# Second layer's keys in one buffer on two partition ranges, queries in both, and the last quarter of the keys read back in two parts

## The chip, the cores and the metric

One core of one Trainium2 chip runs the whole program as one launch. The metric is the device time of an execution in microseconds (us); three executions were timed and their median is what counts. Engines are named as in the profile: PE is TensorE, DVE is VectorE, ACT is ScalarE, POOL is GpSimd, SP is SyncE, which here issues every DMA.

## What is computed

Two transformer layers over 2048 tokens of 128 channels, both with a layer norm in front and a residual sum behind. The first layer is windowed grouped-query attention (16 query heads of 64, 4 key heads) plus a ternary-weight feed-forward. The second layer is the one that the change touches:

```python
x_proj = (x @ w_in.T + b_in).reshape(b, l, h, -1)      # h = 16 heads
q, k, v = jnp.split(x_proj, 3, axis=-1)                # 8 channels a head
att = softmax(einsum('blhd,bmhd->blmh', q, k) * scale, axis=2)   # every key: 2048
opt = einsum('blmh,blhd->blhd', att, v)                # = v times the sum of att
return opt @ w_out.T + b_out
```

beside it a mixture of 8 experts of which one is chosen for the whole sequence (its index comes from the mean over all tokens), with a hidden layer of 512.

## The kernel before

Tokens go in T = 16 tiles of 128. After a prologue (weights, norms, transposes; up to about 55 us) the first layer runs tile by tile in a software pipeline: `step(t, u)` on each engine holds the work of tile t and the lagging parts of tiles t-1 and t-2. The last of these lagging parts is the projection for the second layer: PE makes q, k and v of tile t-2, ACT and POOL split q and k into three bfloat16 parts each (`parts`; the last writer is L417 on POOL, which signals `split_ready`), and SP writes the parts to DRAM with `write_parts`: one DMA for the keys (scr_k, L258) and three for the queries (scr_q, L261). The six products of parts that matter are stacked on partitions, 6 times 8 channels, so a score of one head is one matmul with ROWS = 48 contraction rows.

Keys come back in quarters of 512 tokens (`read_keys`, L270, three DMAs each). Quarters 0 to 2 go to `kst`. Quarter 3 goes to `kst3`, which is the memory of `xqf`, an array of the first layer; so its read waits until the first layer is through with it (`q_done`, `ffx_ready`), and stands behind everything else on SP. The queries of one tile (`qst`, in the memory of `xnT`) come back in two halves of 8 heads (`read_q`, L286).

The second layer goes through the 16 tiles one after the other, for each tile 36 turns in a fixed order (`TURNS`). 32 turns are halves of a head: 1024 keys of one head. PE writes them into two of the eight PSUM banks with two matmuls of 512 columns (`score_half`, L1205); DVE takes their maximum (L855); ACT takes the exponential in place with a running sum (L578). The PSUM holds four such pairs of banks, so PE can start a turn when ACT has finished the turn four before it. First come the 16 heads against keys 0 to 1023, then the 16 heads against keys 1024 to 2047. The other four turns, at positions 14, 20, 26 and 32, use a pair of banks for other work:

- A (14): PE transposes the softmax factors of the tile before (L1284) and makes half of the expert's hidden layer (L1296); ACT applies relu (L668), DVE multiplies v by the factors (L980).
- C (20) and D (32): the expert's second matmuls (L1305), added by DVE (L997).
- B (26): the output projection of the tile before (L1289) and the other half of the hidden layer (L1296); relu on ACT, the sum on DVE (L988).

Eight turns of tile 0 are run early, between the last parts of the first layer (`early`). Turn A of tile 0 waits on PE for the four DMAs of the expert's weights and biases (`exp_in`; the last one is the bias into `outb`), and the first turn of the second 1024 keys of tile 0 waits for quarter 3 of the keys. The order of SP's DMAs is the order of the code.

Of the kernel before, what the change touches and what calls it, by code (L numbers as in the profile page):

```python
# [6 lines left out]
BF16 = mybir.dt.bfloat16  # L7
# [6 lines left out]
P = 128  # L14
# [4 lines left out]
H1, D1 = 16, 8  # L19
# [29 lines left out]
def two_layers(nc, x, wq, wk, wv, wo, q_norm_w, k_norm_w, ffn_w, ln_gamma, ln_beta,  # L49
# [6 lines left out]
    with ExitStack() as ctx:  # L56
# [67 lines left out]
        vT = sb("vT", [P, S])  # L124
        rem = sb("rem", [P, 2, 2, P])
        parts = sb("parts", [P, 2, 3, 2, P], BF16)
        kst = sb("kst", [ROWS, 3, H1, QUART], BF16)
        fT = sb("fT", [P, 6, NS * H1])
        frep = sb("frep", [P, P])
        lnm = sb("lnm", [P, T, NS * H1])  # L130
# [9 lines left out]
        prod = yTs[:, 1]  # L140
        xsc = sp[:, 1].rearrange("p (u t k) c -> p u t k c", u=2, k=2)

        kst3 = xqf[:].rearrange("p a b -> p (a b)").bitcast(BF16).rearrange("p (h n) -> p h n", h=H1)
        qst = xnT[:, 0:S].bitcast(BF16).rearrange("p (h n) -> p h n", n=P)[:, 0:H1, :]
        w1e = xkT[:, 0:FF]
        w2e = xkT[:, FF:2 * FF].rearrange("p (f c) -> p f c", f=FC)
        hT = xkT[:, 2 * FF:3 * FF].rearrange("p (f c) -> p f c", f=FC)
# [29 lines left out]
        p1_ready, rem_ready, p2_ready, split_ready = (  # L177
            sem("p1_ready"), sem("rem_ready"), sem("p2_ready"), sem("split_ready"))
        scr_w = [sem("scr_w0"), sem("scr_w1")]
        kst_in = {0: sem("kst_in0"), 3: sem("kst_in3")}  # L180
        ffx_step = sem("ffx_step")
        gate_step, gate_pe, exp_in = sem("gate_step"), sem("gate_pe"), sem("exp_in")
        q_in = [sem("q_in0"), sem("q_in1")]
# [33 lines left out]
        @block.sync  # L217
        def _(sp_):
            xv = x.rearrange("a (c t p) d -> (a c) p t d", c=NQ, p=P)
            r_of = lambda r: slice(r * HD, (r + 1) * HD)  # L220
            wqv = wq.rearrange("(cph r j d) c -> r d cph j c", cph=2, r=2, j=4)
            wov = wo.rearrange("o (cph r j d) -> o cph r j d", cph=2, r=2, j=4)
            qnv = q_norm_w.rearrange("(cph r j d) -> cph r j d", cph=2, r=2, j=4)

            def load_x(c):
                sp_.dma_start(xs[:, c * TQ:(c + 1) * TQ, :], xv[c]).then_inc(x_in[c], 16)

            load_x(0)
            for cph in (0, 1):
                for r in (0, 1):  # L230
                    sp_.dma_start(wq_nat[r_of(r), cph * 4:cph * 4 + 4, :], wqv[r, :, cph]).then_inc(wa_in, 16)
            sp_.dma_start(w_kv[:, 0:2, :], wk.rearrange("(a p) c -> p a c", p=P)).then_inc(wa_in, 16)
            sp_.dma_start(w_kv[:, 2:4, :], wv.rearrange("(a p) c -> p a c", p=P)).then_inc(wa_in, 16)
            for cph in (0, 1):
                for r in (0, 1):
                    sp_.dma_start(rows[cph * 4:cph * 4 + 4, r_of(r)], qnv[cph, r]).then_inc(wa_in, 16)
            sp_.dma_start(rows[8:10, :], k_norm_w.rearrange("(a p) -> a p", p=P)).then_inc(wa_in, 16)
            sp_.dma_start(rows[10:11, :], ln_gamma.unsqueeze(0)).then_inc(wa_in, 16)
            sp_.dma_start(rows[11:12, :], ln_beta.unsqueeze(0)).then_inc(wa_in, 16)
            for c in range(1, NQ):  # L240
                load_x(c)
            for cph in (0, 1):
                for r in (0, 1):
                    sp_.dma_start(wo_nat[:, cph * 4:cph * 4 + 4, r, :], wov[:, cph, r]).then_inc(wb_in, 16)
            sp_.dma_start(w_nat[:, 0:3, :], w_in.rearrange("(a p) c -> p a c", p=P)).then_inc(wb_in, 16)
            sp_.dma_start(w_nat[:, 3, :], w_out).then_inc(wb_in, 16)
            sp_.dma_start(tern[:], ffn_w).then_inc(wb_in, 16)
            sp_.dma_start(bin_nat[:], b_in.unsqueeze(0)).then_inc(wb_in, 16)
            sp_.dma_start(outb[:, 0, :], b_out.unsqueeze(0).broadcast_to([P, C])).then_inc(wb_in, 16)
            sp_.dma_start(wr_s[:], Wr).then_inc(wb_in, 16)  # L250
            sp_.dma_start(br_s[:], br.unsqueeze(0)).then_inc(wb_in, 16)
            sp_.dma_start(biasm[:], alibi).then_inc(bias_in, 16)

            def write_parts(t, u):


                sp_.wait_ge(split_ready, t + 1)
                sp_.dma_start(scr_k[:, :, tok(t)].rearrange("j p n -> p j n"),  # L258
                              parts[:, u, :, 1, :]).then_inc(scr_w[u], 16)
                for i, (a, n) in enumerate(((0, 3), (3, 2), (5, 1))):  # L260
                    sp_.dma_start(scr_q[a:a + n, :, tok(t)].rearrange("j p n -> p j n"),  # L261
                                  parts[:, u, i:i + 1, 0, :].broadcast_to([P, n, P])).then_inc(scr_w[u], 16)

            def read_keys(q, dst, signal):

                for u in (0, 1):
                    sp_.wait_ge(scr_w[u], (q * (TQ // 2) + TQ // 2) * 64)
                src = scr_k.rearrange("j (d h) n -> (j d) h n", h=H1)
                for a, n in ((0, 3), (3, 2), (5, 1)):
                    sp_.dma_start(dst[a * D1:(a + n) * D1], src[0:n * D1, :, bass.ds(q * QUART, QUART)]  # L270
                                  ).then_inc(signal, 16)

            with sp_.Fori(0, NQ - 1) as q:
                for j in range(TQ):
                    write_parts(q * TQ + j, j % 2)
                read_keys(q, kst[:, bass.ds(q, 1)].rearrange("p a h n -> p (a h) n"), kst_in[0])
            write_parts(T - 4, 0)

            qsrc = scr_q.rearrange("j (d h) n -> (j d) h n", h=H1)
            sp_.wait_ge(win_ready, T)

            def read_q(t, g):
                hs = slice(g * 8, g * 8 + 8)
                sp_.dma_start(qst[0:ROWS, hs, :], qsrc[:, hs, tok(t)]).then_inc(q_in[g], 16)  # L286


            sp_.wait_ge(scr_w[0], (T // 2 - 1) * 64)
            read_q(0, 0)  # L290
            read_q(0, 1)
            write_parts(T - 3, 1)
            write_parts(T - 2, 0)

            sp_.wait_ge(kv_done, T)
            sp_.wait_ge(gate_step, 4)
            e = sp_.value_load(gidx[0:1, 0:1], min_val=0, max_val=EXPERTS - 1)
            sp_.dma_start(w1e, W1[bass.ds(e, 1)].rearrange("e c f -> (e c) f")).then_inc(exp_in, 16)
            sp_.dma_start(c1T[:], b1[bass.ds(e, 1), :].rearrange("e (p f) -> p (e f)", f=FC)).then_inc(exp_in, 16)
            write_parts(T - 1, 1)  # L300
            sp_.dma_start(w2e, W2[bass.ds(e, 1)].rearrange("e (p f) c -> p (e f) c", f=FC)).then_inc(exp_in, 16)
            sp_.dma_start(outb[:, 1, :], b2[bass.ds(e, 1), :].broadcast_to([P, C])).then_inc(exp_in, 16)


            sp_.wait_ge(q_done, T)
            sp_.wait_ge(ffx_ready, T)
            read_keys(NQ - 1, kst3[0:ROWS], kst_in[3])
            ov = out.rearrange("a (t p) d -> (a t) p d", p=P)
            with sp_.Fori(1, T) as t:

                sp_.wait_ge(l_scores, t * NC - H1 // 2)
                read_q(t, 0)
                sp_.wait_ge(l_scores, t * NC)
                read_q(t, 1)
                sp_.wait_ge(o_ready, t)
                sp_.dma_start(ov[bass.ds(t - 1, 1)].rearrange("a p d -> p (a d)"),
                              x1[:, bass.ds(t - 1, 1), :].rearrange("p a d -> p (a d)")).then_inc(stored, 16)
            sp_.wait_ge(o_ready, T)
            sp_.dma_start(ov[T - 1], x1[:, T - 1, :]).then_inc(stored, 16)
            sp_.wait_ge(stored, 16 * T)  # L320
# [704 lines left out]
        def _(pe):  # L1025
# [174 lines left out]
            def score_half(turn, b):  # L1200
                h, c = turn
                for n in range(2):
                    q = 2 * c + n
                    rhs = kst[:, q, h, :] if q < 3 else kst3[0:ROWS, h, :]
                    last = pe.matmul(ps[:, b + n, :], qst[0:ROWS, h, :], rhs, start=True, stop=True)  # L1205
                last.then_inc(l_scores, 1)

            def early(t, step_, *ns):

                if isinstance(t, int) and t == step_:  # L1210
                    for n in ns:
                        if n == 0:
                            pe.wait_ge(bias_added, 2 * T)
                            pe.wait_ge(q_in[0], 16)
                            pe.wait_ge(kst_in[0], 16 * 3 * (NQ - 1))
                        if n >= 2:
                            pe.wait_ge(l_slots, n - 1)
                        score_half(TURNS[n], 2 * (n % 2))
# [115 lines left out]
            def attend(t, first, lagged):  # L1334
                for p, turn in enumerate(TURNS):
# [4 lines left out]
                    if isinstance(turn, tuple):  # L1340
                        h, c = turn
                        if h % 8 == 0 and c == 0:
                            pe.wait_ge(q_in[h // 8], (t + 1) * 16)
                        if first and h == 0:
                            pe.wait_ge(kst_in[3], 48)
                        score_half(turn, b)

                    if turn == "A" and first:
# [59 lines left out]
```

## Time and profile before

| what | us |
|---|---|
| median of 3 runs | 907.21 (906.97 to 907.85) |
| span of the profiled execution, first to last instruction | 907.1 |
| what lies around the span, median less span | 0.1 |
| first layer with its prologue, up to the first early turn | 0 to 255 |
| passage to the second layer | 255 to 299 |
| second layer, steady | 299 to 900 |
| busy: DVE, PE, ACT | 818.4, 813.0, 795.6 |

No time of the profiled execution other than its span is given. Busy shares are averages over stages with different limits, and a busy PE is not a PE at its peak, since each matmul is listed with its whole latency while the next one already runs; so the stretches are read one by one, by what ended the idle time of each engine there.

### The profile page before, as it was taken

Reading aid. Unit: us, or ns where it says so; the run is one execution under the profiler, and the core shown is the slowest. Engines: PE = TensorE matmul, PEld = TensorE weight load, DVE = VectorE, ACT = ScalarE, POOL = GpSimd, SP = SyncE. Lnnn points to the kernel's source line nnn. Section 1 sums busy time; section 2 is a strip of 40 time slices with the busy share of each in tenths; the row PEclk is TensorE's granted clock in tenths of the full one; section 3 lists DMA queues with packets and bytes.
Section 4 is the critical chain, followed back from the end, with each engine's and each line's share of the span. In section 5 each row is a group of like instructions: output and inputs, shape, how many; then the busy total and the mean of one; then the engine's idle time right before and its main releaser. Section 6 shows DMA issues by size and latency. Waiting matters only on the chain.

```text
span 907.1 us, 13693 instructions
## 1 busy us (share of the span) xinstructions
PE 813.0 (90%) x3255; PEld 344.4 (38%) x3255; DVE 818.4 (90%) x1161; ACT 795.6 (88%) x1868; POOL 185.9 (20%) x243
## 2 busy tenths in 40 slices
PE   5667999999976899999999999999999999999996
PEld 4556788778852222213122222212213122222212
DVE  6764999999986799999999999999999999999996
ACT  3883788777875799999999999999999999999996
POOL 4412554455442010110101101010110101101010
PEclk9997999999995555555555555555555555555555
DMA  6000113131314000000000000000000000000000
GB/s 169 1 1 1 28 27 48 26 61 26 48 35 84 8 5 12 0 12 7 4 12 0 12 7 4 7 4 12 0 12 7 4 12 0 12 7 4 12 0 6
DMA packets 45391, 16.69 MB, mean 18 GB/s; under 512 B 35383, under 2 KB 44988, under 8 KB 45244
## 3 DMA queue, kind: packets, MB, share of 16 engines
q1 hardware_dynamic: 45372, 16.47, 8.7%
q8 instruction: 8, 0.13, 0.1%
q14 instruction: 11, 0.09, 0.0%
HBM read 10.70 MB, written 5.77 MB: 18 GB/s over the span
## 4 chain that ended last, share of the span: by engine, by line
ACT 38%; issue 26%; PE 24%; DVE 7%; DMA 2%; SPq 1%; ACTq 1%; POOL 1%; DVEq 0%; POOLq 0%
ACT ps L578 24%; PE ps L1205 9%; ACT sp L560 9%; DVE lnm L855 5%; PE ps L1305 2%; PE ps L1182 2%; PE ps L1165 2%; PE ps L1153 2%; PE ps L1296 2%; PE ps L1289 1%; DMA xqf<-scr_k 1%; ACT pTs L475 1%; PE ps L1134 1%; ACT xkT L668 1%; PE ps L1197 1%
## 5 line engine op out<-in xcount | busy, mean ns | idle before, releaser
L855 DVE TENSOR_REDUCE lnm<-ps 128x1024 f32 (+1 forms) x512 | 587.1, 1214 | 29.1 <-PE ps L1205 24.9
L578 ACT ACTIVATE ps<-ps,lnm 128x1024 f32<-128x1024 f32 x512 | 556.9, 1088 | 26.3 <-DVE lnm L855 24.0
L1205 PE MATMUL ps<-kst,xnT 48*128 48x512 bf16 x768 | 411.4, 614 | 33.4 <-ACT ps L578 7.7
L1205 PEld LDWEIGHTS ps<-kst,xnT 48*128 48x128 bf16 x768 | 64.4, 108 | 390.9 <-ACT ps L578 347.6
L1205 PE MATMUL ps<-xqf,xnT 48*128 48x512 bf16 x256 | 161.3, 630 | 0.0
L444 POOL TENSOR_TENSOR fT<-fT,lnm 128x32 f32<-128x32 f32 x16 | 3.9, 246 | 490.0 <-ACT ps L578 490.0
L560 ACT ACTIVATE sp<-sp,z 128x128 f32<-128x128 f32 x256 | 99.0, 395 | 1.9 <-DVE z L834 1.7
L578 ACT ACTIVATION_READ_ACCUMULATOR ps<-ps,lnm (+1 forms) x512 | 99.5, 194 | 0.0
L405 POOL TENSOR_TENSOR sp<-sp,z 128x512 f32<-128x512 f32 x64 | 65.3, 1041 | 115.5 <-DVE z L843 115.5
L560 ACT ACTIVATION_READ_ACCUMULATOR sp<-sp,z 128x1 f32 x256 | 49.7, 194 | 0.0
L1134 PE MATMUL ps<-xqf,wqT 128*128 (+1 forms) x256 | 35.5, 296 | 10.8 <-POOL win L374 10.4
L1182 PE MATMUL ps<-pTs,vs 128*64 128x256 f32 x256 | 34.7, 390 | 10.3 <-ACT pTs L475 10.1
L341 POOL TENSOR_TENSOR fT<-fT,cst 128x16 f32<-128x16 f32 x15 | 43.6, 2908 | 1.2
L818 DVE TENSOR_TENSOR sp<-ps,biasm 128x512 f32<-128x512 f32 x64 | 41.0, 683 | 1.7 <-PE ps L1153 1.3
L1305 PEld LDWEIGHTS ps<-xkT 128*128 128x128 f32 x128 | 29.7, 323 | 31.8 <-ACT ps L578 31.0
L1305 PE MATMUL ps<-xkT 128*128 128x128 f32 x128 | 39.1, 461 | 2.9
L1296 PE MATMUL ps<-xn1T,xkT 128*128 (+1 forms) x128 | 36.8, 442 | 3.0 <-DMA outb<-in_L_ffn_b 3.0
L834 DVE TENSOR_REDUCE z<-sp 128x8 f32<-128x1024 f32 x32 | 38.7, 1210 | 0.1
L1134 PEld LDWEIGHTS ps<-xqf,wqT 128*128 128x128 f32 x256 | 32.6, 207 | 13.8 <-POOL win L374 10.9
L1153 PE MATMUL ps<-ks,qs 64*128 64x128 f32 x512 | 36.9, 284 | 0.7 <-DVE ks L888 0.3
L1205 PEld LDWEIGHTS ps<-xqf,xnT 48*128 48x128 bf16 x256 | 31.7, 124 | 13.8 <-issue 11.7
L1165 PE MATMUL ps<-ident,sp 128*128 128x128 f32 x256 | 35.9, 283 | 0.3 <-ACT xkT L475 0.3
(160 smaller groups left out, 723.2 us busy)
## 6 DMA issues: line engine op xcount, KB each, us to landing
xnT<-scr_q SPq DMA_DIRECT2D x32, 96.0 KB, 2.2
scr_k<-parts SPq DMA_DIRECT2D x16, 96.0 KB, 1.9
scr_q<-parts SPq DMA_DIRECT2D x16, 96.0 KB, 1.9
kst<-scr_k SPq DMA_DIRECT2D x3, 384.0 KB
xs<-in_L_attn_x SPq DMA_DIRECT2D x4, 256.0 KB, 3.1
biasm<-in_alibi SPq DMA_DIRECT2D x1, 1024.0 KB, 5.6
scr_q<-parts SPq DMA_DIRECT2D x16, 64.0 KB, 1.7
out<-x SPq DMA_DIRECT2D x16, 64.0 KB, 1.6
```

The source lines that it names most:

```text
L341: return pool.tensor_tensor(o, i, cst[:, col:col + 1].broadcast_to([P, n]), ALU.pow)
L405: pool.tensor_tensor(sp[:, u, hs, :], sp[:, u, hs, :], z0[:, u, 2, hs].unsqueeze(2).broadcast_to([P, 4, P]), ALU.mult).then_inc(probs_read ...
L560: last = act.activation(sp[:, u, s, :], sp[:, u, s, :], ACT.Exp, bias=z0[:, u, 0, s:s + 1], accum_out=z0[:, u, 1, s:s + 1])
L578: act.activation(bank(b, 2), bank(b, 2), ACT.Exp, bias=col(lnm), accum_out=col(lz)).then_inc(l_slots, 1)
L855: dve.tensor_reduce(lnm[:, bass.ds(t, 1), i:i + 1].rearrange("p a b -> p (a b)"), bank(b, 2), AX.X, ALU.max, negate=True).then_inc(l_max, 1)
L1134: last = pe.matmul(qv[:, j // 4, j % 4 // 2, j % 2], wqT[:, j, :], xqT[:, tok(t)], start=True, stop=True)
L1153: last = pe.matmul(ps[:, 2 * h + r, (2 * b + a) * P:(2 * b + a + 1) * P], qs[rr, u, 4 * h + 2 * a + b, :], ks[rr, u, h, b, :], start=True, ...
L1165: last = pe.transpose(ps[:, 4 + r, s * P:(s + 1) * P], sp[:, u, 8 * h + 4 * r + s, :], ident[:])
L1182: last = pe.matmul(ps[r * HD:(r + 1) * HD, 6, b * 256:(b + 1) * 256], vs[:, u, b, g * HD:(g + 1) * HD], pTs[:, h, 4 * r + 2 * b:4 * r + 2 ...
L1205: last = pe.matmul(ps[:, b + n, :], qst[0:ROWS, h, :], rhs, start=True, stop=True)
L1296: last = pe.matmul(ps[:, 2 * (AT["AB"[g]] % BUFS), n * P:(n + 1) * P], w1e[:, f:FF:FC], xn1T[:, tok(t)], start=True, stop=True)
L1305: last = pe.matmul(ps[:, 2 * (AT["CD"[g]] % BUFS), 0:C], hT[:, f, :], w2e[:, f, :], start=(n == 0), stop=(n == 1))
```

## The change

`kst` gets 128 partitions and two slots: quarters 0 and 2 lie on partitions 0 to 47, quarters 1 and 3 on partitions 64 to 111, quarter q in slot q // 2. `qst` becomes a buffer of its own and holds the queries twice, on the same two ranges; each read of queries is two DMAs. The two matmuls of a turn then take their operands from different partition ranges. No operand of the second layer lies in the first layer's memory any more. On SP the loop over the first three quarters is written out, the first queries are read right behind quarter 2, `write_parts` is split into keys and queries, and quarter 3 is read in two parts: its first three tiles as soon as they are written, its last tile behind that tile's key write, ahead of that tile's query writes and of the last two DMAs of the expert.

```diff
-        kst = sb("kst", [ROWS, 3, H1, QUART], BF16)
+        kst = sb("kst", [P, 2, H1, QUART], BF16)
+        qst = sb("qst", [P, H1, P], BF16)
...
-            with sp_.Fori(0, NQ - 1) as q:
+            for q in range(NQ - 1):
                 for j in range(TQ):
-                    write_parts(q * TQ + j, j % 2)
-                read_keys(q, kst[:, bass.ds(q, 1)].rearrange("p a h n -> p (a h) n"), kst_in[0])
-            write_parts(T - 4, 0)
+                    write_keys(q * TQ + j, j % 2, scr_w[j % 2])
+                    write_queries(q * TQ + j, j % 2)
+                for u in (0, 1):
+                    sp_.wait_ge(scr_w[u], (q + 1) * (TQ // 2) * 64)
+                read_keys(q * TQ, TQ, kst_in)
...
-            sp_.wait_ge(win_ready, T)
 
             def read_q(t, g):
                 hs = slice(g * 8, g * 8 + 8)
-                sp_.dma_start(qst[0:ROWS, hs, :], qsrc[:, hs, tok(t)]).then_inc(q_in[g], 16)
-
-
-            sp_.wait_ge(scr_w[0], (T // 2 - 1) * 64)
+                for r in (0, 1):
+                    sp_.dma_start(qst[64 * r:64 * r + ROWS, hs, :], qsrc[:, hs, tok(t)]).then_inc(q_in[g], 16)
+
             read_q(0, 0)
             read_q(0, 1)
-            write_parts(T - 3, 1)
-            write_parts(T - 2, 0)
+            for t in range(T - 4, T - 1):
+                write_keys(t, t % 2, scr_w[t % 2])
+                write_queries(t, t % 2)
+            sp_.wait_ge(scr_w[0], (T // 2) * 64)
+            sp_.wait_ge(scr_w[1], (T // 2 - 1) * 64)
+            read_keys(T - TQ, TQ - 1, kst_tail)
 
             sp_.wait_ge(kv_done, T)
             sp_.wait_ge(gate_step, 4)
...
-            write_parts(T - 1, 1)
+            write_keys(T - 1, 1, scr_tail)
+            sp_.wait_ge(scr_tail, 16)
+            read_keys(T - 1, 1, kst_tail)
+            write_queries(T - 1, 1)
...
-            sp_.wait_ge(q_done, T)
-            sp_.wait_ge(ffx_ready, T)
-            read_keys(NQ - 1, kst3[0:ROWS], kst_in[3])
+            sp_.wait_ge(scr_w[1], (T // 2) * 64 - 16)
...
                 for n in range(2):
-                    q = 2 * c + n
-                    rhs = kst[:, q, h, :] if q < 3 else kst3[0:ROWS, h, :]
-                    last = pe.matmul(ps[:, b + n, :], qst[0:ROWS, h, :], rhs, start=True, stop=True)
+                    rows = slice(64 * n, 64 * n + ROWS)
+                    last = pe.matmul(ps[:, b + n, :], qst[rows, h, :], kst[rows, c, h, :], start=True, stop=True)
```

The waits on `q_in`, `kst_in` and `kst_tail` on PE count accordingly.

## Rows read from the trace of the kernel before

**Rows 1.** Page: granted TensorE clock in 40 slices of the span, tenths of full speed.

```profile
PEclk9997999999995555555555555555555555555555
```

**Rows 2.** Waits, 318 to 902 us: who waited for whom, us in total, times, longest.

```profile
DVE lnm L855 <- PE ps L1205: 15.4, 30, 0.6
ACT ps L578 <- DVE lnm L855: 15.0, 45, 0.4
```

**Rows 3.** Timeline around turns B and C: start, us, instruction, idle before and releaser.

```profile
462.92 0.60 PE L1205 MATMUL ps<-kst,xnT 48*128 48x512 bf16 x1
...
463.20 0.28 DVE L988 TENSOR_TENSOR x<-x,ps 128x128 f32 x1
...
463.32 0.63 PE L1205 MATMUL ps<-xqf,xnT 48*128 48x512 bf16 x1
...
464.08 5.75 DVE L855 TENSOR_REDUCE lnm<-ps 128x1024 f32 x5 [0.60 <-PE ps L1205]
...
469.75 0.28 DVE L997 TENSOR_TENSOR x<-x,ps 128x128 f32 x1
...
470.15 5.75 DVE L855 TENSOR_REDUCE lnm<-ps 128x1024 f32 x5
```

**Rows 4.** Timeline around turn A of the next tile.

```profile
489.00 2.57 PE L1205 MATMUL ps<-kst,xnT 48*128 48x512 bf16 x5
489.48 0.27 DVE L980 TENSOR_TENSOR optT<-vT,ps 128x128 f32<-128x128 f32 x1
...
490.17 5.75 DVE L855 TENSOR_REDUCE lnm<-ps 128x1024 f32 x5 [0.42 <-PE ps L1205]
```

**Rows 5.** Groups of PE by line and form, 100 to 250 us: busy us, mean ns, idle.

```profile
L1153 PE MATMUL ps<-ks,qs 64*128 64x128 f32 x368 | 26.7, 284 | 0.4
...
L1134 PE MATMUL ps<-xqf,wqT 128*128 x192 | 24.6, 281 | 0.0
```

**Rows 6.** Timeline of the passage to the second layer.

```profile
255.02 1.03 PE L1205 MATMUL ps<-kst,xnT 48*128 48x512 bf16 x4
...
269.05 1.22 DVE L855 TENSOR_REDUCE lnm<-ps 128x1 f32<-128x1024 f32 x1 [0.71 <-PE ps L1205]
...
272.67 1.75 SPq L261 DMA_DIRECT2D scr_q<-parts  x3
...
280.23 1.22 DVE L855 TENSOR_REDUCE lnm<-ps 128x1 f32<-128x1024 f32 x1 [0.36 <-PE ps L1205]
...
283.44 0.40 SPq L258 DMA_DIRECT2D scr_k<-parts  x1
...
283.88 1.58 SPq L261 DMA_DIRECT2D scr_q<-parts  x3
```

**Rows 7.** Timeline of the passage, from the expert's last DMA on.

```profile
286.12 0.35 SPq L302 DMA_DIRECT2D outb<-in_L_ffn_b  x1
...
286.69 2.37 SPq L270 DMA_DIRECT2D xqf<-scr_k  x3
...
290.33 1.27 PE L1296 MATMUL ps<-xn1T,xkT 128*128 128x128 f32 x4 [2.96 <-DMA outb<-in_L_ffn_b]
...
292.61 2.36 DVE L855 TENSOR_REDUCE lnm<-ps 128x1 f32<-128x1024 f32 x2 [3.04 <-PE ps L1205]
...
298.42 0.58 PE L1205 MATMUL ps<-kst,xnT 48*128 48x512 bf16 x1 [5.00 <-DMA xqf<-scr_k]
...
299.47 3.48 DVE L855 TENSOR_REDUCE lnm<-ps 128x1 f32<-128x1024 f32 x3 [4.50 <-PE ps L1205]
```

**Rows 8.** Page: DMA issues, KB each, median us from issue to landing.

```profile
xnT<-scr_q SPq DMA_DIRECT2D x32, 96.0 KB, 2.2
scr_k<-parts SPq DMA_DIRECT2D x16, 96.0 KB, 1.9
```

**Rows 9.** DMA view, 187 to 198 us in 40 slices: GB/s, one quarter's read-back.

```profile
GB/s 106 0 0 0 0 0 0 0 0 164 235 272 182 194 179 145 71 71 56 52 60 60 48 48 60 82 104 112 104 89 63 67 56 75 89 74 19 11 7 7
```

**Rows 10.** DMA view, 251 to 255.5 us in 40 slices: GB/s, both query reads.

```profile
GB/s 110 2 143 142 7 0 0 0 0 0 0 0 0 0 0 0 0 89 182 228 207 130 123 203 230 200 107 46 5 0 0 0 0 0 0 0 0 0 0 0
```

More of the change, by code:

```diff
@@ L141, in two_layers @@
         xsc = sp[:, 1].rearrange("p (u t k) c -> p u t k c", u=2, k=2)
-        kst3 = xqf[:].rearrange("p a b -> p (a b)").bitcast(BF16).rearrange("p (h n) -> p h n", h=H1)
-        qst = xnT[:, 0:S].bitcast(BF16).rearrange("p (h n) -> p h n", n=P)[:, 0:H1, :]
         w1e = xkT[:, 0:FF]
@@ L179, in two_layers @@
         scr_w = [sem("scr_w0"), sem("scr_w1")]
-        kst_in = {0: sem("kst_in0"), 3: sem("kst_in3")}
+        kst_in, kst_tail, scr_tail = sem("kst_in"), sem("kst_tail"), sem("scr_tail")
         ffx_step = sem("ffx_step")
@@ L252, in _, with write_keys, write_queries @@
             sp_.dma_start(biasm[:], alibi).then_inc(bias_in, 16)
-            def write_parts(t, u):
+            def write_keys(t, u, signal):
                 sp_.wait_ge(split_ready, t + 1)
                 sp_.dma_start(scr_k[:, :, tok(t)].rearrange("j p n -> p j n"),
-                              parts[:, u, :, 1, :]).then_inc(scr_w[u], 16)
+                              parts[:, u, :, 1, :]).then_inc(signal, 16)
+            def write_queries(t, u):
                 for i, (a, n) in enumerate(((0, 3), (3, 2), (5, 1))):
@@ L262, in write_parts, with read_keys @@
                                   parts[:, u, i:i + 1, 0, :].broadcast_to([P, n, P])).then_inc(scr_w[u], 16)
-            def read_keys(q, dst, signal):
-                for u in (0, 1):
-                    sp_.wait_ge(scr_w[u], (q * (TQ // 2) + TQ // 2) * 64)
+            def read_keys(t0, n_tiles, signal):
+                q = t0 // TQ
+                r0, cols = (q % 2) * 64, slice((t0 - q * TQ) * P, (t0 - q * TQ + n_tiles) * P)
                 src = scr_k.rearrange("j (d h) n -> (j d) h n", h=H1)
@@ L269, in read_keys @@
                 for a, n in ((0, 3), (3, 2), (5, 1)):
-                    sp_.dma_start(dst[a * D1:(a + n) * D1], src[0:n * D1, :, bass.ds(q * QUART, QUART)]
-                                  ).then_inc(signal, 16)
-            with sp_.Fori(0, NQ - 1) as q:
+                    sp_.dma_start(kst[r0 + a * D1:r0 + (a + n) * D1, q // 2, :, cols],
+                                  src[0:n * D1, :, t0 * P:(t0 + n_tiles) * P]).then_inc(signal, 16)
+            for q in range(NQ - 1):
                 for j in range(TQ):
-                    write_parts(q * TQ + j, j % 2)
-                read_keys(q, kst[:, bass.ds(q, 1)].rearrange("p a h n -> p (a h) n"), kst_in[0])
@@ L1213, in early @@
                             pe.wait_ge(bias_added, 2 * T)
-                            pe.wait_ge(q_in[0], 16)
-                            pe.wait_ge(kst_in[0], 16 * 3 * (NQ - 1))
+                            pe.wait_ge(q_in[0], 32)
+                            pe.wait_ge(kst_in, 16 * 3 * (NQ - 1))
                         if n >= 2:
@@ L1342, in attend @@
                         if h % 8 == 0 and c == 0:
-                            pe.wait_ge(q_in[h // 8], (t + 1) * 16)
+                            pe.wait_ge(q_in[h // 8], (t + 1) * 32)
                         if first and h == 0:
-                            pe.wait_ge(kst_in[3], 48)
+                            pe.wait_ge(kst_tail, 96)
                         score_half(turn, b)
```

## The prediction

> **What bounds the kernel now.** I read the stretches first, then the waits of the long one, then its timeline turn by turn, and last the passage between the layers and its DMAs. From the passage on the granted clock of PE stays at the lower of its two levels, 1.2 GHz [rows 1]; there a matmul of 512 columns follows the one before it after 0.40 to 0.43 us (462.92 to 463.32 [rows 3]). The second layer takes two thirds of the span, and a turn of it is one pair of matmuls, one maximum on DVE, one exponential on ACT. Maxima run back to back at (5.75 - 1.21) / 4 = 1.135 us (five in 5.75, the single one 1.21 to 1.22 [rows 3, 6]), so DVE is the engine that nearly never rests: between 318 and 902 us it waits 30 times for PE, 15.4 us in all, which is two waits in each of 15 tiles [rows 2]. ACT waits for DVE 45 times, 15.0 us [rows 2]: it follows DVE with about 1.0 us to spare in a tile. The reader is to see that PE, long busy as it looks, is late in two turns out of 36, and that all there is to win in the steady stretch is those two waits.
>
> Why two: after turn B, PE begins the next scores at 462.92; the second matmul of the pair starts at 463.32 and ends at 463.95; DVE, which has finished its addition L988 at 463.48, starts at 464.08 [rows 3]. After turn A the pair starts at 489.00 and DVE at 490.17, after 0.42 us [rows 4]. After turn C there is no such wait: the addition L997 starts at 469.75, the next maximum at 470.15, 0.40 us later [rows 3]. That is the undisturbed cost of an addition.
>
> In the passage two stalls count: PE stands 2.96 us for the expert's last DMA at turn A and 5.00 us for the keys of quarter 3 three turns later; DVE 3.04 and 4.50 us behind them [rows 7].
>
> **The two partition ranges.** The trace has such a pair in the first layer: L1153 alternates between partitions 0 to 63 and 64 to 127 and takes 26.7 / 368 = 0.073 us a record, L1134, on all 128 partitions with as many columns, 24.6 / 192 = 0.128 [rows 5]. With a last record's latency of 0.28 off each batch of 16 the ratio comes near two. So I take it that the two matmuls of a turn run side by side. The pair's end comes about 0.42 us earlier; bounds are 0 (no overlap) and 0.43 (the whole second matmul).
>
> After B the scores would end at 462.92 + 0.62 = 463.54, DVE would start 0.13 later (as 463.95 to 464.08) at 463.67. Without any wait it would start at 463.20 + 0.40 = 463.60. So it starts at 463.67 instead of 464.08: 0.41 us. After A: scores at 489.00 + 0.62 + 0.13 = 489.75; DVE is free at 489.48 + 0.40 = 489.88; it starts there instead of at 490.17: 0.29 us. Together 0.70 us, 15 times: 10.5 us. As a bound, all 30 waits without their hand-offs of 0.13: 15.4 - 3.9 = 11.5 us.
>
> Can ACT take it? It has 1.0 us a tile, 0.7 is asked. After A and B its relu puts it about 0.3 us behind; after C and D, where DVE has an addition and ACT nothing, it catches up. If that failed, PE would get its banks later and half of the 0.70 would come back as a new wait: 5.3 us, the lower bound. All other turns have cover: PE's pair is needed two maxima (2.27 us) after the bank comes free, and lasts 1.04 today.
>
> **The copies of the queries.** Each half is now two DMAs, one more issue on SP a half. The second half is asked for at the start of a tile and needed eight turns later (8 x 1.135 = 9.1 us) against 2.2 us to land [rows 8]; the first half has almost as long. Cost nothing; were the cover gone, an issue and its landing would show once a tile. The early read behind quarter 2 and the written-out loop lie where SP only waits: nothing.
>
> **The passage.** Early turns 0 to 7 also get shorter. At full clock four score matmuls take 1.03 us [rows 6], about 0.2 each: one is saved ahead of turn 4 in PE's own order (turn 3) and one in turn 4 itself, for which DVE waits 0.71 us at 269.05 [rows 6]; turn 7 runs at 1.2 GHz, and DVE waits 0.36 us for it, of which 0.28 can go [rows 6]. DVE's next work there is what the last tile's parts are split from, so the last key write is issued 0.2 + 0.2 + 0.28 = 0.7 us sooner, at 282.74 instead of 283.44.
>
> From there SP's order is longer: write landed after 1.9 us [rows 8], 284.64; three reads, 2.37 us of issuing as today [rows 7], 287.0; three query writes 1.58 us [rows 6], 288.6; the expert's last DMA 0.66 us after these (285.46 to 286.12 [rows 6, 7]), 289.25; it releases PE after 4.2 us (286.12 to 290.33 [rows 7]), 293.45. So the expert's wait grows by 3.1 us, while the wait for the keys goes: the last tile's keys are issued by 287.0 and needed three turns behind A. DVE reaches the first turn after A today 2.28 us after PE's release [rows 7], now 0.43 sooner: 295.3; two maxima later, at 297.57, it takes the turn for which it now starts at 299.47 [rows 7]. That is 1.9 us. I take off 0.5, because the key write queues behind the read of the other three tiles. That read starts when tile 14's query writes, whose issue ends at 274.42 [rows 6], have landed, about 275.9; a whole quarter moves for 7.4 us (slices 9 to 35 of 0.275 [rows 9]), three tiles for 5.6 by bytes and 7.4 by pieces, so till 283.4 to 285.2. Left: 1.4 us.
>
> The bounds of this term: if the expert's bias lands as fast as a query read (2.2 us), 2.0 more and nothing taken off, 3.9 us gained. If the last tile's read takes as long as today's quarter, 298.42 - 286.69 = 11.7 us from its first issue [rows 7], the expert's DMAs behind it come at about 297.2, and 1.9 us are lost. The row nearest to it is the two query reads: pieces of the same 256 bytes, 192 KB moved in slices 17 to 27 of 0.11 us, 1.2 us [rows 10], whereas the quarter's pieces of 1 KB fall to 48 to 70 GB/s in the middle [rows 9]. Small pieces are the quick ones here, so I take the value near the quick end.
>
> The Trainium skill ("DMA: Bandwidth & Descriptors", Specifications) says the opposite: below 512 bytes a transfer misses line rate, as it is done by read, modify and write. By it the tail's pieces would be the slow ones, and the passage would lose; what this trace shows of such pieces ([rows 10] beside [rows 9]) doesn't bear that out.
>
> **Sum.** 10.5 (A and B, tiles 1 to 15) + 0.1 (B of tile 0) + 1.4 (passage) = 12.0 us. The profiled execution's span is 907.1, the runs' median 907.2, 0.1 above it; 907.2 - 12.0 is 895.2 us.
>
> **Rivals.** A difference under 0.2%, 1.8 us, can't be told from none by a measurement of this kernel.
>
> 1. *As forecast*, 895.2 (own range 892.5 to 898): 0.60.
> 2. *The wait moves to ACT*: ACT frees the banks later once DVE presses on, and half of the steady gain comes back. For it: ACT's room is only 0.3 us more than what is asked; against it: it has two turns a tile to catch up. 907.2 - 5.3 - 1.4 = 900.5: 0.14.
> 3. *The tail read is slow*, as in the bound above: 907.2 - 10.6 + 1.9 = 898.5: 0.11.
> 4. *More than forecast*: every hand-off vanishes in the slack (11.5) and the expert's data land early (3.9): 891.8: 0.05.
> 5. *No overlap*: the two ranges run one after the other as now. Then 0.3 us of the passage is left (the keys' wait goes, the expert's grows, without the 0.7 and 0.43): 906.9: 0.06. Rows 5 speak against it.
> 6. *Slower*: changing the partition range makes PE finish one matmul before the next starts. Then a pair costs 0.60 + 0.63 = 1.23 us [rows 3] instead of 0.85, above DVE's 1.135. It decides once a pair lasts over about 1.13 us, sooner by what turns A to D take of PE; 512 turns by 0.095 us are 49 us: at least 956. Against it: L1153 changes range at every record and is the quick one [rows 5]. 0.04.
>
> The Trainium skill ("TensorEngine Tiling", Key Properties) knows such a stop: a change of tiling mode drains TensorE, a change of tile within one mode does not. By the first half rival 6 would hold if the ranges counted as two modes; by the second, and by [rows 5], they are two tiles of one.
>
> Faster by over 0.2%: rivals 1 to 4, 0.90; within: rival 5, 0.06; slower: rival 6, 0.04. The range 891 to 901 takes in the first four with the bounds of their terms and leaves out 0.10, and what of the steady term I mis-size.
>
> **What would show it.** Right: the two matmuls of a turn start within some 0.1 us of each other; DVE's waits for PE behind A and B shrink to the hand-off, 15.4 us to about 5; a tile gets 0.7 us shorter; ACT's waits for DVE fall to about 5 us; the expert's wait in the passage ends near 293.5 and none for keys follows. Wrong: matmuls of a pair still 0.43 apart (rival 5), DVE waiting as often with PE waiting longer for ACT (rival 2), PE released at A after 296 (rival 3), or the granted clock leaving its level, which I don't count on and which could give at most the 1 us of bound 11.5.

## The result, and the profile after

The changed kernel takes 886.36 us (885.37 to 888.2, 4 runs) against 907.14 before: 0.977 of it, 95% interval 0.9755 to 0.9784. That is 20.8 us less; the forecast was 12.0 less, 895.2, and its range ended at 891. The direction and the overlap were right; the price of an addition on DVE was not, and with it the size.

The profiled execution's span is 886.4 us, 20.7 below that of before. (Where a run lists both, its time is 1.8 us above its span, in either kernel, and not 0.1 as the forecast read off; since the sum was taken off the median, that moved nothing.) In the code after, the scores are L1208, the maximum L859, the exponential L582, the additions L1001 (C, D) and L992 (B), the product at A L984.

The timeline of the kernel after around turns C, B, D and, a tile later, A (start, us, instruction, idle before with its releaser), which answers to [rows 3, 4]:

```profile
451.32 0.27 DVE L1001 TENSOR_TENSOR x<-x,ps 128x128 f32 x1
451.51 5.74 DVE L859 TENSOR_REDUCE lnm<-ps 128x1024 f32 x5
...
456.89 1.23 PE L1208 MATMUL ps<-kst,qst 48*128 48x512 bf16 x4
457.17 0.27 DVE L992 TENSOR_TENSOR x<-x,ps 128x128 f32 x1
...
457.63 5.75 DVE L859 TENSOR_REDUCE lnm<-ps 128x1024 f32 x5 [0.19 <-PE ps L1208]
...
463.30 0.28 DVE L1001 TENSOR_TENSOR x<-x,ps 128x128 f32 x1
463.49 5.74 DVE L859 TENSOR_REDUCE lnm<-ps 128x1024 f32 x5
...
477.51 0.61 PE L1208 MATMUL ps<-kst,qst 48*128 48x512 bf16 x2 [0.51 <-ACT ps L582]
...
482.82 0.27 DVE L984 TENSOR_TENSOR optT<-vT,ps 128x128 f32<-128x128 f32 x1
...
483.10 5.75 DVE L859 TENSOR_REDUCE lnm<-ps 128x1024 f32 x5
```

Both matmuls of a turn are listed with 0.61 us together (477.51), the latency of one, and behind B the maximum starts 0.74 us after the first of them (456.89 to 457.63) in place of 1.16 [rows 3]. And then the row that the forecast did not have: at D the next maximum starts 0.19 us after the start of the addition (463.30 to 463.49). Before, it was 0.40 at D, which the forecast called the undisturbed cost of an addition. (By the order of the turns the addition at 469.75 of [rows 3] is that of D, though [rows 3] and the forecast call it C.) That of C stands ahead of B:

```profile
457.12 0.27 DVE L997 TENSOR_TENSOR x<-x,ps 128x128 f32 x1
...
457.54 5.75 DVE L855 TENSOR_REDUCE lnm<-ps 128x1024 f32 x5
```

From the addition (at A the product) to the next maximum the four turns now take 0.46 (B), 0.28 (A), 0.19 (C) and 0.19 us (D); before, they took 0.88, 0.69, 0.42 and 0.40. The differences are 0.42, 0.41, 0.23 and 0.21: 1.27 us a tile, against 0.70 forecast.

The tile did get that much shorter. From the chain that ended last (start, us, what), the maximum behind one turn and behind the same turn a tile later, first before (turn B), then after (turn D):

```profile
464.08 1.24 DVE lnm L855
...
502.80 1.24 DVE lnm L855
```

```profile
426.05 1.23 DVE lnm L859
463.49 1.23 DVE lnm L859
```

38.72 us against 37.44. From the waits after, 306 to 881 us (who waited for whom, total, times, longest), with the busy rows of the page, whose first figures are busy us and mean ns:

```profile
DVE lnm L859 <- PE ps L1208: 2.8, 15, 0.2
```

```profile
L859 DVE TENSOR_REDUCE lnm<-ps 128x1024 f32 (+1 forms) x512 | 586.5, 1212 | 12.4 <-PE ps L1208 12.4
L582 ACT ACTIVATE ps<-ps,lnm 128x1024 f32<-128x1024 f32 x512 | 557.6, 1091 | 5.5 <-DVE lnm L859 2.1
```

DVE's waits for PE fall from 15.4 us [rows 2] to 2.8, one a tile, and ACT no longer waits for DVE in this stretch at all: its 45 waits, 15.0 us, are gone.

The passage after, which answers to [rows 6, 7]:

```profile
256.10 0.61 PE L1208 MATMUL ps<-kst,qst 48*128 48x512 bf16 x4
...
281.86 0.39 SPq L256 DMA_DIRECT2D scr_k<-parts  x1
...
286.94 2.25 SPq L271 DMA_DIRECT2D kst<-scr_k  x3
...
291.42 0.34 SPq L310 DMA_DIRECT2D outb<-in_L_ffn_b  x1
...
294.44 1.27 PE L1299 MATMUL ps<-xn1T,xkT 128*128 128x128 f32 x4 [9.50 <-DMA outb<-in_L_ffn_b]
...
296.30 5.75 DVE L859 TENSOR_REDUCE lnm<-ps 128x1 f32<-128x1024 f32 x5 [8.73 <-PE ps L1208]
```

Both kernels have to be compared from the first early score on (255.02 before, 256.10 after), because the stretch ahead of it varies by about 2 us between executions (this kernel and the runs below start it at 254.3 to 256.3 us; in the prologue the granted clock falls at different moments). The first turn of the second 1024 keys, two maxima behind 296.30, starts at 298.57, 42.5 us after the first early score; before it was 299.47, 44.5 us. So the passage gives 2.0 us, and on PE one stall of 9.50 us for the expert's bias stands where there were two. DVE's stalls did not shrink by it: 8.73 us stand where 3.04 and 4.50 stood [rows 7], 1.2 us more. What the passage gains is gained ahead of them, where the last key write is issued 25.8 us after the first early score (281.86) and not 28.4 [rows 6].

The difference of the spans adds up so: ahead of the passage -1.1; passage 2.0; rest of tile 0 0.7 (299.47 to the reduction that opens tile 1 at 320.93, now 298.57 to 319.37); the 15 tiles behind it 19.1 (to the last such reduction, at 899.60 and 878.92): 20.7.

### The profile page after: what moved, and what is told of

The parts are those of the page before. It is cut to its first block, busy times and chain, and to the rows that moved or that the text cites. A ratio compares the mean times of both kernels' runs of the same rounds, so it can differ in the third digit from the quotient of the medians.

```text
span 886.4 us, 13632 instructions
## 1 busy us (share of the span) xinstructions
PE 615.0 (69%) x3255; PEld 313.8 (35%) x3255; DVE 815.3 (92%) x1161; ACT 790.1 (89%) x1868; POOL 185.8 (21%) x243
## 4 chain that ended last, share of the span: by engine, by line
ACT 49%; issue 29%; PE 10%; DVE 8%; DMA 1%; SPq 1%; ACTq 1%; POOL 1%; DVEq 0%; POOLq 0%
ACT ps L582 33%; ACT sp L564 9%; DVE lnm L859 5%; PE ps L1186 2%; PE ps L1157 2%; PE ps L1169 2%; ACT xkT L672 2%; PE ps L1208 1%; PE ps L1138 1%; ACT pTs L479 1%; DVE yTs L731 1%; ACT vs L479 1%; DVE st L703 1%; DMA scr_k<-parts 1%; ACT parts L645 1%
## 5 line engine op out<-in xcount | busy, mean ns | idle before, releaser
L859 DVE TENSOR_REDUCE lnm<-ps 128x1024 f32 (+1 forms) x512 | 586.5, 1212 | 12.4 <-PE ps L1208 12.4
L582 ACT ACTIVATE ps<-ps,lnm 128x1024 f32<-128x1024 f32 x512 | 557.6, 1091 | 5.5 <-DVE lnm L859 2.1
L1208 PE MATMUL ps<-kst,qst 48*128 48x512 bf16 x1024 | 302.0, 603 | 173.5 <-ACT ps L582 172.9
L1208 PEld LDWEIGHTS ps<-kst,qst 48*128 48x128 bf16 x1024 | 52.0, 101 | 404.2 <-ACT ps L582 376.7
L582 ACT ACTIVATION_READ_ACCUMULATOR ps<-ps,lnm (+1 forms) x512 | 102.3, 200 | 0.0
L1308 PE MATMUL ps<-xkT 128*128 128x128 f32 x128 | 39.1, 461 | 16.1 <-ACT ps L582 16.1
L1299 PEld LDWEIGHTS ps<-xn1T,xkT 128*128 128x128 f32 x128 | 32.6, 327 | 11.0 <-issue 10.0
L1169 PE MATMUL ps<-ident,sp 128*128 128x128 f32 x256 | 35.3, 279 | 0.5 <-ACT xkT L479 0.3
L887 DVE COPY qs<-ps 128x1024 f32<-128x1024 f32 x16 | 19.5, 1222 | 16.9 <-PE ps L1138 14.7
```

Source lines behind the costliest of these rows:

```text
L582: act.activation(bank(b, 2), bank(b, 2), ACT.Exp, bias=col(lnm), accum_out=col(lz)).then_inc(l_slots, 1)
L859: dve.tensor_reduce(lnm[:, bass.ds(t, 1), i:i + 1].rearrange("p a b -> p (a b)"), bank(b, 2), AX.X, ALU.max, negate=True).then_inc(l_max, 1)
L1169: last = pe.transpose(ps[:, 4 + r, s * P:(s + 1) * P], sp[:, u, 8 * h + 4 * r + s, :], ident[:])
L1208: last = pe.matmul(ps[:, b + n, :], qst[rows, h, :], kst[rows, c, h, :], start=True, stop=True)
L1299: last = pe.matmul(ps[:, 2 * (AT["AB"[g]] % BUFS), n * P:(n + 1) * P], w1e[:, f:FF:FC], xn1T[:, tok(t)], start=True, stop=True)
L1308: last = pe.matmul(ps[:, 2 * (AT["CD"[g]] % BUFS), 0:C], hT[:, f, :], w2e[:, f, :], start=(n == 0), stop=(n == 1))
```

## The experiments

Theory A: the whole steady gain is that the matmuls of a turn overlap, and PE was late for DVE at all four turns A to D, not only where the profile prints a wait. Theory B: part of it comes from the separate buffers or the new order of the DMAs. Theory C: an addition really cost 0.40 us, by contention at PSUM with matmuls at its side, and overlap took that away. All edits are against the changed kernel.

**One range (e1).** All buffers and DMAs stay.

```diff
-                    rows = slice(64 * n, 64 * n + ROWS)
+                    rows = slice(0, ROWS)
```

> The changed kernel with both matmuls of a turn on partitions 0 to 47 (the scores of the odd quarters are left out, those of the even ones are made twice); buffers, DMAs and their order as in the changed kernel. Theory A (the gain is the overlap of the two matmuls: PE stops being late at all four turns A, B, C and D, 1.26 us a tile): the tile goes back from 37.45 to 38.7 us, the additions on DVE again cost 0.40 us up to the next maximum at C and D, time 905 to 908. Theory B (the gain comes from the separate buffers or the new order of the DMAs): the tile stays near 37.5 us, time 886 to 889.

907.2 us (10 runs), ratio to before 0.9992 (0.9982 to 1.0002). Timeline around C and B, and the chain's two maxima a tile apart:

```profile
455.31 0.28 DVE L1001 TENSOR_TENSOR x<-x,ps 128x128 f32 x1
455.71 5.75 DVE L859 TENSOR_REDUCE lnm<-ps 128x1024 f32 x5
...
461.38 0.28 DVE L992 TENSOR_TENSOR x<-x,ps 128x128 f32 x1
462.27 5.75 DVE L859 TENSOR_REDUCE lnm<-ps 128x1024 f32 x5 [0.61 <-PE ps L1208]
```

```profile
849.86 1.24 DVE lnm L859
...
888.61 1.24 DVE lnm L859
```

The tile is back at 38.75 us, the addition at 0.40 and 0.89. The steady gain of the change is the overlap; buffers and order alone give nothing that shows in the time (1.6 us at most, by the interval). Theory B falls for the steady stretch. Theory C is not yet excluded by these rows, as the two matmuls of a pair overlap here no more.

**Ranges alone (e2).** The order of SP's DMAs as before, the last quarter read whole and last.

```diff
-            read_keys(T - TQ, TQ - 1, kst_tail)
...
-            read_keys(T - 1, 1, kst_tail)
...
+            for u in (0, 1):
+                sp_.wait_ge(scr_w[u], (T // 2) * 64)
+            read_keys(T - TQ, TQ, kst_tail)
```

> The changed kernel with the old order on SP: last quarter read whole and last, first queries read late. Theory A: the tile stays at 37.45 us; in the passage the expert's data come about 6 us sooner than in the changed kernel and the keys again decide, so the whole is within 2 us of the changed kernel, 885 to 888. Theory B (the split read-back carries part of the gain): 890 or more.

886.4 us (886.12 to 886.9), the same as the changed kernel; ratio to before 0.9763 (0.9747 to 0.9779). Timeline of its passage:

```profile
280.79 0.39 SPq L256 DMA_DIRECT2D scr_k<-parts  x1
...
289.66 2.36 DVE L861 TENSOR_REDUCE lnm<-ps 128x1 f32<-128x1024 f32 x2 [3.15 <-PE ps L1210]
...
295.76 1.47 PE L1210 MATMUL ps<-kst,qst 48*128 48x512 bf16 x6 [5.71 <-DMA kst<-scr_k]
296.40 3.49 DVE L861 TENSOR_REDUCE lnm<-ps 128x1 f32<-128x1024 f32 x3 [4.39 <-PE ps L1210]
```

The two stalls of before are back: DVE stands 3.15 us at turn A and 4.39 behind PE's wait of 5.71 for the keys, 7.5 us together, against one of 8.73 in the changed kernel. So the split read-back removes one stall and makes DVE's other one longer by a little more than that; from the first early score (254.76) to the turn at 296.40 it is 41.6 us here and 42.5 in the changed kernel, a difference that the times of the runs don't show.

**Expert first (e3).** The two DMAs that the tail read had been put ahead of are issued before the last key write.

```diff
+            sp_.dma_start(w2e, W2[bass.ds(e, 1)].rearrange("e (p f) c -> p (e f) c", f=FC)).then_inc(exp_in, 16)
+            sp_.dma_start(outb[:, 1, :], b2[bass.ds(e, 1), :].broadcast_to([P, C])).then_inc(exp_in, 16)
             write_keys(T - 1, 1, scr_tail)
...
```

> The changed kernel with the expert's last two DMAs moved ahead of the last tile's key write. If PE's 9.5 us wait at turn A of tile 0 is the expert's bias standing behind the tail read on SP, the wait goes, the last tile's keys decide three turns later at about 292 to 293, and the time falls by 4 to 6.5 us, to about 881. If the queues themselves are the limit (the bytes of the keys hold up the expert's data wherever they are issued), it falls by less than 2 us.

880.9 us (880.1 to 881.53), ratio 0.9701 (0.9684 to 0.9717). Timeline:

```profile
286.02 1.27 PE L1299 MATMUL ps<-xn1T,xkT 128*128 128x128 f32 x4 [1.99 <-DMA outb<-in_L_ffn_b]
286.16 2.24 SPq L271 DMA_DIRECT2D kst<-scr_k  x3
...
290.99 1.23 DVE L859 TENSOR_REDUCE lnm<-ps 128x1 f32<-128x1024 f32 x1 [0.76 <-PE ps L1208]
```

The 9.50 us wait was SP's order; 1.99 of it is left, and DVE stands 0.76 us for the keys. The read of the tail still begins only at 286.16, 5.2 us after the key write was issued (280.94).

**Quarter in three parts (e4).** Tiles 12 and 13 are read as soon as both are written, 14 behind its own key write, 15 behind its own; the expert first as in e3.

```diff
...
+            read_keys(T - 4, 2, kst_tail)
+            write_keys(T - 2, 0, scr_tail)
+            write_queries(T - 2, 0)
+            sp_.wait_ge(scr_tail, 16)
+            read_keys(T - 2, 1, kst_tail)
...
```

> The same, and the last quarter read in three parts: tiles 12 and 13 as soon as both are written, tile 14 behind its own key write, tile 15 behind its own. If the last key write landed late (5.1 us) because the read of three tiles stood in front of it, it lands after about 2 us now, no wait for keys or expert is left in the passage, and the time is 7 to 9 us under the changed kernel, about 878. If the landing of a write followed by a read is slow by itself, it is no faster than the run with the expert alone moved, about 881.

879.46 us (878.8 to 880.68), ratio 0.9683 (0.9666 to 0.9699). DMA view of the changed kernel, 276 to 292 us, and of this one, 278 to 292 (KB, median us from issue to landing), and this one's timeline:

```profile
scr_k<-parts SPq DMA_DIRECT2D x1, 96.0 KB, 5.1
```

```profile
scr_k<-parts SPq DMA_DIRECT2D x1, 96.0 KB, 2.8
```

```profile
282.98 11.40 DVE L864 TENSOR_REDUCE lnm<-ps 128x1 f32<-128x1024 f32 x10 [0.30 <-PE ps L1213]
```

With the read of three tiles out of its way the last key write lands after 2.8 us instead of 5.1, though not after the 1.9 of [rows 8]: now the expert's DMAs stand ahead of it. Ten maxima run in a row through the place of the old stalls. Over the changed kernel that is 6.9 us, just under the 7 to 9 expected (7.8 by the two ratios to before); the second step adds 1.4 us to e3, less than half of what was expected of it, since e3 had only a few short waits left.

**A shorter second matmul on one range (e5).** As e1, but the pair ends 0.21 us sooner while DVE and ACT have the same work.

```diff
+                    w = QUART // (1 + n)
-                    last = pe.matmul(ps[:, b + n, :], qst[rows, h, :], kst[rows, c, h, :], start=True, stop=True)
+                    last = pe.matmul(ps[:, b + n, 0:w], qst[rows, h, :], kst[rows, c, h, 0:w], start=True, stop=True)
```

> As the first run (both matmuls on partitions 0 to 47), the second one of 256 instead of 512 columns, so that a quarter of the scores is left as it was in PSUM; the pair is still serial but ends 0.21 us sooner, and DVE and ACT have the same work. Theory A (an addition costs DVE 0.20 us, and the 0.40 at turns C and D is PE being late there too): C and D come down to about 0.20, A and B by 0.2 each, the tile to about 37.9 us, the time to about 894. Theory C (an addition costs 0.40 as long as matmuls run side by side with it, by contention at PSUM, and overlapping takes that away): C and D stay at 0.35 or more, the tile at 38.2 or more, the time at 900 or more.

893.56 us (2 runs). Timeline around A, C and B:

```profile
445.41 0.28 DVE L984 TENSOR_TENSOR optT<-vT,ps 128x128 f32<-128x128 f32 x1
445.89 5.75 DVE L859 TENSOR_REDUCE lnm<-ps 128x1024 f32 x5 [0.21 <-PE ps L1209]
...
450.81 0.82 PE L1209 MATMUL ps<-kst,qst 48*128 48x512 bf16 x2
451.56 0.28 DVE L1001 TENSOR_TENSOR x<-x,ps 128x128 f32 x1
451.76 5.75 DVE L859 TENSOR_REDUCE lnm<-ps 128x1024 f32 x5
...
457.43 0.28 DVE L992 TENSOR_TENSOR x<-x,ps 128x128 f32 x1
458.10 5.75 DVE L859 TENSOR_REDUCE lnm<-ps 128x1024 f32 x5 [0.40 <-PE ps L1209]
```

0.48, 0.20 and 0.67 us: each about 0.2 less than with the full serial pair, as theory A has it. Theory C is not excluded by this alone: the pair at C now ends at 451.63, only 0.07 us into the addition, so the shorter matmul leaves hardly any matmul beside it. What excludes it stands in the trace of e1, at turn C of tile 0, where the pair is full and serial but started a little earlier:

```profile
300.23 2.14 PE L1208 MATMUL ps<-kst,qst 48*128 48x512 bf16 x4
...
301.09 0.28 DVE L1001 TENSOR_TENSOR x<-x,ps 128x128 f32<-128x128 f32 x1
...
301.30 1.23 DVE L859 TENSOR_REDUCE lnm<-ps 128x1 f32<-128x1024 f32 x1
```

The first pair lasts 1.03 us, till 301.26, so a matmul runs beside the addition for 0.17 us, and the next maximum starts 0.21 us after it all the same. Theory C falls; 0.40 was PE being late.

**Both matmuls of half length (e6).**

```diff
+                    w = QUART // 2
-                    last = pe.matmul(ps[:, b + n, :], qst[rows, h, :], kst[rows, c, h, :], start=True, stop=True)
+                    last = pe.matmul(ps[:, b + n, 0:w], qst[rows, h, :], kst[rows, c, h, 0:w], start=True, stop=True)
```

> The changed kernel with both matmuls of a turn of 256 columns (half of the scores is left as it was in PSUM). Theory A says that after the overlap PE is late only by what DVE's remaining wait at turn B exceeds a hand-off, 0.06 us a tile: the tile falls from 37.45 by 0.1 us at most, the time stays within 2 us of 886.4. If PE's time still runs in the ring of banks (PE, DVE, ACT and back), the tile falls by 0.4 us or more, the time by over 6 us.

881.79 us (2 runs), 4.6 below the changed kernel: neither number. The reduction that opens a tile stands at 317.61 and, 14 tiles later, at 837.59, so a tile takes 37.14 us, 0.31 less, not 0.1. Timeline around B:

```profile
454.39 0.28 DVE L992 TENSOR_TENSOR x<-x,ps 128x128 f32 x1
454.64 5.75 DVE L859 TENSOR_REDUCE lnm<-ps 128x1024 f32 x5
```

I had made the forecast's mistake a second time: 0.06 was the printed wait of 0.19 less a hand-off of 0.13. Against the undisturbed 0.20, B still had 0.26 (0.46) and A 0.08 (0.28) to give: 0.34, of which 0.31 came. So theory A holds with the right measure, and PE's remainder in the changed kernel is 0.3 us a tile.

**A shorter maximum (e7).**

```diff
-                                  bank(b, 2), AX.X, ALU.max, negate=True).then_inc(l_max, 1)
+                                  bank(b, 2)[:, 0:960], AX.X, ALU.max, negate=True).then_inc(l_max, 1)
```

> The changed kernel with DVE's maxima over 960 of the 1024 columns (64 scores a turn are left out of the maximum alone), 64 / 0.96 = 67 ns less a turn. If DVE binds the changed kernel, the tile falls till ACT binds: 32 exponentials of 1.09 us, two pairs of relu of 0.62 and one exponential of 0.22 are 36.3 us, so by about 1.1 us, and the time to about 870. If ACT binds already, as the chain that ends last has it (33% of it on the exponential, 5% on the maximum), the tile stays at 37.4 us, the time at 885 to 887.

870.26 us (2 runs). Two maxima a tile apart, from the chain:

```profile
790.92 2.17 DVE lnm L859 x2
...
827.32 2.17 DVE lnm L859 x2
```

36.40 us: the sum of ACT's own times, 36.3. So DVE binds the changed kernel and ACT is close behind, though the chain that ended last puts 49% of the span to ACT and 8% to DVE; in a row of engines that feed each other without a gap, the chain's shares didn't tell which of them was the one to shorten.

**Both together (e8).** e4 with e7's maximum (as a softmax's shift, the maximum cancels).

> The expert's DMAs first and the quarter in three parts, together with maxima over 960 of 1024 columns (64 scores a turn are left out of the maximum; it is only the shift of the softmax, which cancels). If the two gains lie in different stretches (passage 6.9 us, steady 16.1 us), they add: 879.5 - 16.1 is 863.4, within 1.5 us. If the faster DVE only meets the keys or the expert's data earlier in the passage, part of it is lost there and the time stays above 866.

861.43 us (861.27 to 861.68), ratio 0.9495 (0.9479 to 0.951), the fastest here, 2 us under the sum expected and 0.5 outside its margin. Before took 906.76 on that chip, 1.1 us less than beside e4; e4's ratio there would be 878.0, and 16.1 less is 861.9. The gains add.

## Why the prediction was wrong, point by point

- *Overlap of the two ranges*: right. The pair ends about 0.42 us earlier, and L1153 of the first layer [rows 5] was the right witness.
- *The waits behind A and B*: right in place, and B's size too (0.41 forecast, 0.42 measured). At A 0.29 was forecast and 0.41 measured.
- **The step that failed** is "That is the undisturbed cost of an addition", 0.40 us from [rows 3]. The runs show 0.19 to 0.20 in its place (after, e5; at most 0.21 in tile 0 of e1). At C and D PE was late as well, by 0.23 and 0.21, and the same 0.40 was the floor against which A was measured. In the sum, the term of 10.5 for A and B came out at 12.5, and C and D, put at nothing, at 6.6. The row that shows PE late at D was in the trace of before: the second matmul of the pair that DVE took at 470.15 is

```profile
469.38 0.63 PE L1205 MATMUL ps<-xqf,xnT 48*128 48x512 bf16 x1
```

  It ends at 470.01, and the maximum starts 0.14 later, the hand-off by which the forecast itself recognised PE at B (463.95 to 464.08). No wait is printed there because DVE was idle only from the addition's end, 470.03, to 470.15. With 0.20 the forecast's own method gives 0.41 at B, 0.42 at A and 0.20 at C and D: 1.23 us a tile, 18.5 us in 15 tiles, and with its other two terms 887.2 in place of 895.2.
- *The bound of 11.5 us* was none. It was the sum of the printed waits less a hand-off each, and left out the two turns a tile at which nothing is printed; the 15 tiles gave 19.1.
- *ACT has 1.0 us a tile to spare*: wrong in the same way, as the sum of printed waits. e7 shows ACT at 36.40 us a tile, 2.3 below the 38.72 of before. Fed by DVE just in time, its exponentials stand 1.13 us apart, as DVE's maxima do; when it is behind (e7), 1.09. That is room that no wait shows. Rival 2, which stood on it, had no ground.
- *The copies of the queries* cost nothing that shows, as forecast: e1 carries them and takes as long as before.
- *The passage*: 1.4 forecast, 2.0 measured, but near it by luck, through errors that nearly cancel. The last key write came 2.7 us sooner after the first early score where 0.7 was forecast (2.0 more). It took 5.1 us to land, not 1.9 plus 0.5, since the whole read of three tiles stood ahead of it (e4) (2.7 less). And the expert's last DMA released PE 3.0 us after its issue (291.42 to 294.44), not 4.2 (1.2 more).
  Part of the earlier key write is the granted clock: it fell to the lower level for good at 272 us before and only at 276 to 278 after, and before also had the lower level from about 259 to 262 us, which after had not. How much of that the change decides is left open. e1, on one range, has both as before had them; e5, on one range with less work for PE, has the stretch from 259 us on and its last fall at 274 to 276. On two ranges the last fall comes at 274 to 278 us, and the earlier stretch is there in e4 and e6 and not in the others. The last key write came 26.7 us after the first early score with that stretch (e4) and 26.0 and 26.2 without (e2, e3), which makes an estimate of 0.6 us for it, of the 2.7.
  Not all of the 2.0 is the overlap's either: e1, on one range, has 43.4 us (254.27 to 297.70) where before has 44.5 and after 42.5.
  The pieces of 256 bytes were quick, as taken from [rows 10]: in e4 the turn that needs the tail's three reads, issued from 285.85 us on, starts on PE at 290.02, and DVE's row of ten maxima runs on. The Trainium skill's rule on transfers below 512 bytes ("DMA: Bandwidth & Descriptors", Specifications) decided nothing here.
- *Rival 4* came nearest in the time, but not by its mechanism: the expert's data released PE later than before (38.3 us after the first early score against 35.3), and the gain beyond the forecast lay at C and D.
- *Rivals 5 and 6*: refuted by the pair of 0.61 us. That the granted clock wouldn't matter in the steady stretch was right; it stays at 1.2 GHz.

## What to carry to other kernels

A printed wait is not the loss: to find what a late engine costs, compare the spacing of two instructions with the same pair where the suspect is surely early, and if the trace has no such place, take the spacing as an upper bound, not as the price of the work between them. A stage of three engines that feed each other can hide delays in gaps too short to be printed: taking away PE's lateness gave 19.1 us in 15 tiles here, where its printed waits sum to 15.4. Which engine was next was shown by shortening the work of one engine at a time (e6, e7). When a transfer is moved up in a queue, put a number to what it is moved past: here the split read-back was worth nothing until the expert's two DMAs that it had overtaken went ahead of it again.

## What the runs showed of the hardware

Two bfloat16 matmuls of 48 rows by 512 columns on partitions 0 to 47 and 64 to 111 are listed with 0.61 us, against 1.03 us for the pair on one range, at a granted clock of 1.2 GHz throughout, and the maximum that waits for the pair starts 0.42 us sooner after its start. A maximum over 1024 columns of PSUM repeats every 1.135 us on DVE, and a 128-column addition between two of them adds 0.19 to 0.20 us, though it is listed with 0.27 to 0.28. A 96 KB write to DRAM that takes 1.9 us as the median of its 16 took 2.8 behind the expert's four DMAs (e4) and 5.1 behind a read of 576 KB and the first two of those (the changed kernel), on the same queue.
